# Two chained sign convolutions on eight cores: images in pairs by PSUM bank, first-layer signs by ScalarE and GpSimd, and band rows written from 28 partitions

### Which function is being tuned?

```python
def ste_sign(x): return jnp.where(x >= 0, 1, -1)

def conv(x, kernel):     # depthwise, 3x3, SAME; kernel [3, 3, 256, 1]
    return jax.lax.conv_general_dilated(ste_sign(x), ste_sign(kernel).reshape(kh, kw, 1, C * mult),
        window_strides=(1, 1), padding='SAME', feature_group_count=C, ...)

def gn(v):               # G=32 groups of 8 channels; mean and variance over H, W, 8 channels
    return ((g - m) / jnp.sqrt(s + 1e-5)).reshape(v.shape)

# x: [16, 112, 112, 256] f32
x = x + conv(gn(x), L0_conv_kernel)
x = x + conv(gn(x), L1_conv_kernel)
```

### What was edited?

- Two images of one group are one unit (a pair, 32 of them), laid out channel by channel. A matmul has 224 columns in place of 112. There are 2 PSUM slots of four banks in place of 4 slots of two banks; work on a slot is released bank by bank (four parts of two channels).
- Loads are of one pair (0.8 MB) into 19 buffers; a store is of one pair.
- Layer 0's operand holds 0 or -1, and a constant row in the matmul with the band sums makes up for it. Its values come from ScalarE (Sign, odd image) and GpSimd (subtract and multiply by 2^120, even image), and GpSimd clips both. VectorE makes them only for the first four images. VectorE also takes the image sums of images 1, 3 and 5.
- The taps of all channels are loaded to 28 partitions, so the rows with their 28 copies stand in SBUF and are stored partition by partition, one group at a time; the bands of a group replace those of two groups before. Half of the first bands is loaded from ScalarE's queue.
- Pair 1 is loaded ahead of the first bands. Warm-up matmuls have 512 columns, and four matmuls of zeros stand in the last part.

```diff
...
-BUFFERS = 7
-SLOTS = 4
-SLOT_PITCH = 128
-MEAN1_AT = W
-MEANS0_AT = W + 1
...
-WARM_UP = (45, 12, 22)
+PAIRS = ITEMS // PAIR
+GROUP_PAIRS = N // PAIR
+BUFFERS = 19
+FETCHED, DEEPER = 8, 4
+SLOTS = 2
...
+BANK_CHANNELS = 512 // SLOT_PITCH
+MEANS_CHANNEL = GROUP - BANK_CHANNELS
+PARTS = tuple(range(c, c + BANK_CHANNELS) for c in range(0, GROUP, BANK_CHANNELS))
+PLACE_AHEAD, STORE_ROWS_AHEAD = 5, 4
+FIRST_LOAD_BANDS_PAIR = 2
+WARM_UP = (26, 6, 5)
+LAST_WARM_UP = 4
+WARM_W = 512
...
+SUMS = 8
...
+DVE_SUMMED = (1, 3, 5)
...
+STEEP = 2.0 ** 120
...
-    band_rows = nc.dram_tensor("band_rows", [LAYERS * COPIES, ROW_W], FP8, kind="Internal").ap()
+    band_rows = nc.dram_tensor("band_rows", [COPIES, GROUPS, ROW_W], BYTE, kind="Internal").ap()
...
-        blocks = sb("blocks", [H, BUFFERS, BLOCK, GROUP, W], F32)
...
+        pairs = sb("pairs", [H, BUFFERS, GROUP, PAIR, W], F32)
...
+        rows = sb("rows", [COPIES, ROW_W], FP8)
+        first_tap_sums = sb("first_tap_sums", [1, 3, GROUP, LAYERS, TAPS], F32)
...
+        def pieces(p):
+            return {PAIRS - 1: GROUP // BANK_CHANNELS, PAIRS - 2: HALVES}.get(p, 1)
...
+        def place_taps(g):
+            row = rows[:, M:M + GROUP_BANDS].rearrange("r (l c d t) -> r l c d t", l=LAYERS, d=TAPS, t=PITCH)
+            for dy in range(TAPS):
+                nc.vector.tensor_scalar(row[:, :, :, :, TAPS - 1 - dy],
+                                        row_taps[:, g, :, :, dy, :].rearrange("r c l d -> r l c d"),
+                                        -4.0, None, ALU.mult, saturate=False).then_inc(taps_placed, 1)
+        def store_rows(queue, g):
+            queue.wait_ge(taps_placed, TAPS * (g + 1))
+            queue.dma_start(band_rows[:, g, :], rows[:, :].bitcast(BYTE)).then_inc(rows_stored, DMA)
+        def load_bands(queue, g, first, end, signal, partitions=range(0, H, COPIES)):
+            for h in partitions:
+                src = bass.AP(band_rows.tensor, g * ROW_W + M + 1 - h + first,
+                              [[GROUPS * ROW_W - 1, COPIES], [1, end - first]])
+                queue.dma_start(bands[h:h + COPIES, g % BAND_RING, first:end].bitcast(BYTE), src).then_inc(signal, DMA)
...
-            def store_rows(layer, c0, c1, signal):
-                sp.dma_start(
-                    band_rows[layer * COPIES:(layer + 1) * COPIES, M + c0 * BAND_ROW:M + c1 * BAND_ROW].rearrange(
-                        "r (c t) -> c r t", c=c1 - c0),
-                    tap_rows[c0:c1, layer * BAND_ROW:(layer + 1) * BAND_ROW].unsqueeze(1).broadcast_to(
-                        [c1 - c0, COPIES, BAND_ROW])).then_inc(signal, DMA)
...
+            def load(p):
+                if p >= BUFFERS:
+                    sp.wait_ge(stored[p % BUFFERS], p // BUFFERS * DMA)
+                sp.dma_start(pair(p), x[p]).then_inc(loaded[p % BUFFERS], DMA)
+            def store(p, channels):
+                sp.dma_start(out[p, :, channels, :, :], pair(p)[:, channels, :, :]).then_inc(stored[p % BUFFERS], DMA)
+            sp.dma_start(row_taps[:, :, :, :, :, :].rearrange("r g c l a b -> r (g c l a b)"),
+                         bass.AP(k.tensor, 0, [[0, COPIES], [1, CC * LAYERS * TAPS * TAPS]])
+                         ).then_inc(row_taps_loaded, DMA)
+            load(0)
+            load(1)
+            sp.wait_ge(constants_set, GAPS)
+            sp.wait_ge(rows_stored, DMA)
+            load_bands(sp, 0, 0, FIRST_BANDS, bands_loaded[0], range(0, H // 2, COPIES))
+            sp.wait_ge(first_sums_set, NEXT_SUMS)
+            sp.wait_ge(first_sums0_filled, 1)
+            load_first_sums(sp, 0, FIRST_BANDS, bands_loaded[0])
+            load(2)
...
+            for p in range(3, FETCHED):
+                load(p)
+            store_rows(sp, 1)
+            fetched = FETCHED
+            for p in range(PAIRS):
+                while fetched <= min(p + FETCHED + min((p + 1) // 2, DEEPER), PAIRS - 1):
+                    load(fetched)
+                    fetched += 1
+                for piece in range(pieces(p)):
+                    size = GROUP // pieces(p)
+                    sp.wait_ge(added, len(PARTS) * p + len(PARTS) // pieces(p) * (piece + 1))
+                    store(p, slice(piece * size, (piece + 1) * size))
+                for g in range(1, GROUPS):
+                    if g >= BAND_RING and p == store_rows_pair(g):
+                        store_rows(sp, g)
+                    if p == load_bands_pair(g):
+                        sp.wait_ge(rows_stored, DMA * (g + 1))
+                        if g >= BAND_RING:
+                            sp.wait_ge(conv1_ready, len(PARTS) * GROUP_PAIRS * (g - 1))
+                        load_bands(sp, g, 0, REGION - 1, bands_loaded[g])
+                        load_sums(sp, g)
             for b in range(BUFFERS):
...
+                sp.wait_ge(stored[b], sum(pieces(p) for p in range(PAIRS) if p % BUFFERS == b) * DMA)
...
+            def clip0(i):
+                nc.gpsimd.tensor_scalar(sign_of(0, i, slice(0, GROUP)), (compared if i % PAIR else steep)[:, :, :],
+                                        0.0, -1.0, ALU.min, ALU.max).then_inc(sign0_ready, 1)
+            def total(p):
+                pool.wait_ge(conv_sum_ready, PAIR * (p + 1))
+                if p >= SUMS:
+                    pool.wait_ge(means_ready, p - SUMS + 1)
...
+                    pool.wait_ge(conv_sum_ready, PAIR * (p + 1) + PAIR)
+                    nc.gpsimd.tensor_tensor(where, where, first, ALU.add).then_inc(totals_ready, 1)
+                else:
+                    nc.gpsimd.tensor_tensor(where, image_sums(p), first, ALU.add).then_inc(totals_ready, 1)
+            total(0)
+            for p in range(PAIRS - 1):
+                if p + SLOTS < PAIRS:
+                    even, odd = (p + SLOTS) * PAIR, (p + SLOTS) * PAIR + 1
+                    pool.wait_ge(means_taken, p + 1)
+                    if p:
+                        pool.wait_ge(sign0_ready, PAIR * p)
+                    nc.gpsimd.tensor_scalar(steep[:, :, :], item(even), minus_mean0(even), STEEP,
+                                            ALU.add, ALU.mult).then_inc(steep_ready, 1)
+                    pool.wait_ge(conv0_ready, p + 1)
+                    pool.wait_ge(steep_ready, p + 1)
+                    clip0(even)
+                    pool.wait_ge(compared_ready, p + 1)
+                    clip0(odd)
+                total(p + 1)
...
+            def sum_conv(i):
+                p = i // PAIR
+                act.wait_ge(conv0_ready, p + 1)
+                if p >= SUMS:
+                    act.wait_ge(totals_ready, p - SUMS + 1)
                 if i >= RING:
...
                     act.wait_ge(conv_sum_ready, i - RING + 1)
...
+                nc.scalar.activation(unread[1][:, i % RING, :, :], slot_of(i), ACT.Copy,
+                                     accum_out=conv_sums[:, p % SUMS, i % PAIR:i % PAIR + 1]).then_inc(conv_sum_ready, 1)
...
             def compare(i):
...
+                p = i // PAIR - SLOTS
+                act.wait_ge(means_taken, p + 1)
+                if p:
+                    act.wait_ge(sign0_ready, PAIR * p)
+                nc.scalar.activation(compared[:, :, :], item(i), ACT.Sign, bias=minus_mean0(i)).then_inc(compared_ready, 1)
...
+            act.wait_ge(idle_set, 1)
+            nc.scalar.activation(probe[:, :], idle[:, 0:1], ACT.Sign)
+            store_rows(act, 0)
...
+            act.wait_ge(constants_set, GAPS)
+            act.wait_ge(rows_stored, DMA)
+            load_bands(act, 0, 0, FIRST_BANDS, bands_loaded[0], range(H // 2, H, COPIES))
...
+            summed = SLOTS * PAIR
+            for p in range(PAIRS):
+                if p == PAIRS - 1:
+                    sum_last_conv()
+                else:
+                    for j in range(PAIR):
+                        sum_conv(p * PAIR + j)
+                sum_images(summed, summed + PAIR)
+                summed += PAIR
+                if p + SLOTS < PAIRS:
+                    compare((p + SLOTS) * PAIR + 1)
+                if p == 1:
+                    sum_images(summed, summed + PAIR)
+                    summed += PAIR
...
+            def sum_image(i):
+                dve.wait_ge(loaded[i // PAIR], DMA)
+                nc.vector.tensor_reduce(image_sum(i), item(i), AXES.XY, ALU.add, negate=True).then_inc(dve_sum_ready, 1)
...
+            def sign0(i):
+                dve.wait_ge(own_mean0_ready, i + 1)
+                nc.vector.tensor_scalar(sign_of(0, i, slice(0, GROUP)), item(i), own_mean0(i), 1.0,
+                                        ALU.is_ge, ALU.subtract).then_inc(first_sign0_ready, 1)
+            sum_image(1)
+            dve.wait_ge(constants_set, FIRST_ONES)
+            sign0(0)
+            sign0(1)
+            sum_image(3)
...
+            def take_means(p):
+                dve.wait_ge(means_ready, p + 1)
+                if p + SLOTS < PAIRS:
```

(152 more changed lines are left out.)

447 lines of the change are left out of this document (188 added, 259 removed).

### What did one profiled run look like?

The page is one execution under the profiler, slowest core; times in us unless marked ns, Lnnn a source line. Parts: engine busy times, 40 slices in busy tenths (PEclk is TensorE's granted clock), DMA queues, the critical chain, the costliest instruction groups (busy, mean ns, idle before and its releaser), DMA issues.

```text
span 250.2 us, 8514 instructions; the slowest of 8 cores (242.2 to 250.2 us)
## 1 busy us (share of the span) xinstructions
PE 191.5 (77%) x3287; PEld 188.6 (75%) x3287; DVE 170.3 (68%) x210; ACT 152.9 (61%) x313; POOL 14.9 (6%) x74
## 2 busy tenths in 40 slices
PE   7558949970003975989896987996978999999981
PEld 7558949970003975989895987995978999999980
DVE  3215957950005647698885795897767999999992
ACT  0638935710008529598875695796866899997520
POOL 4000000000000000000000000000000000000000
PEclk9758977996555696899998897999979999999998
DMA  5899970000599999999999999999998444554474
GB/s 120 179 201 228 246 194 17 17 17 14 109 235 192 206 296 354 261 257 355 315 296 386 326 307 351 283 373 325 296 313 285 131 134 131 181 185 155 134 238 153
DMA packets 10598, 55.00 MB, mean 220 GB/s; under 512 B 3278, under 2 KB 3726, under 8 KB 9102
## 3 DMA queue, kind: packets, MB, share of 16 engines
q1 hardware_dynamic: 10558, 54.45, 74.7%
HBM read 28.13 MB, written 26.31 MB: 218 GB/s over the span
## 4 chain that ended last, share of the span: by engine, by line
PE 53%; DMA 31%; issue 7%; SPq 5%; ACT 1%; DVE 1%; POOLq 0%; ACTq 0%; POOL 0%; DVEq 0%
PE slots L475 49%; DMA band_rows<-tap_rows 22%; DMA blocks<-x 9%; PE slots L455 3%; SPq L230 2%; SPq L210 1%; DVE blocks L421 1%; ACT unread L327 1%; DMA taps<-k 1%; ACT compared L341 0%; SPq L258 0%; SPq L252 0%; SPq L218 0%; SPq L207 0%; DVE tap_rows L373 0%
## 5 line engine op out<-in xcount | busy, mean ns | idle before, releaser
L475 PE MATMUL slots<-signs,bands 112*128 112x112 bf16 (+1 forms) x3072 | 179.3, 221 | 17.9 <-issue 14.9
L475 PEld LDWEIGHTS slots<-signs,bands 112*128 112x128 fp8e4 (+1 forms) x3072 | 173.2, 104 | 19.4 <-issue 19.3
L316 ACT ACTIVATE unread<-blocks 112x896 bf16<-112x896 f32 x64 | 60.2, 941 | 31.6 <-DMA blocks<-x 31.6
L421 DVE TENSOR_TENSOR blocks<-blocks,slots 112x896 f32<-112x896 f32 (+1 forms) x66 | 69.2, 1052 | 9.6 <-PE slots L475 9.4
L415 DVE SCALAR_TENSOR_TENSOR signs<-slots,blocks 112x896 bf16<-112x896 f32 x64 | 73.7, 1152 | 1.1 <-PE slots L455 1.0
L327 ACT ACTIVATE unread<-slots 112x896 bf16<-112x896 f32 x64 | 58.4, 913 | 21.2 <-PE slots L475 14.0
L403 DVE TENSOR_SCALAR signs<-compared 112x896 bf16<-112x896 bf16 x26 | 10.3, 397 | 35.4 <-ACT compared L341 28.8
L455 PE MATMUL slots<-pair_sums,averager 112*112 112x3 f32 x60 | 10.0, 237 | 29.0 <-POOL pair_sums L298 28.2
L407 DVE TENSOR_SCALAR signs<-blocks,means 112x896 bf16<-112x896 f32 x34 | 23.3, 686 | 12.5 <-ACT means L333 11.9
L455 PEld LDWEIGHTS slots<-pair_sums,averager 112*112 112x112 f32 x60 | 8.8, 188 | 29.4 <-issue 29.4
L341 ACT ACTIVATE compared<-blocks,means 112x896 bf16<-112x896 f32 x26 | 26.8, 1030 | 0.0
(11 more groups left out here) (20 smaller groups left out, 8.5 us busy)
## 6 DMA issues: line engine op xcount, KB each, us to landing
out<-blocks SPq DMA_DIRECT2D x30, 784.0 KB, 13.2
blocks<-x SPq DMA_DIRECT2D x13, 1568.0 KB, 15.9
blocks<-x SPq DMA_DIRECT2D x12, 392.0 KB, 7.7
bands<-band_rows SPq DMA_DIRECT2D x8, 222.5 KB
out<-blocks SPq DMA_DIRECT2D x2, 392.0 KB, 3.6
out<-blocks SPq DMA_DIRECT2D x4, 196.0 KB, 3.1
bands<-band_rows SPq DMA_DIRECT2D x8, 74.6 KB
band_rows<-tap_rows SPq DMA_DIRECT2D x2, 213.2 KB
```

The lines of the kernel that those rows point to most:

```text
L316: nc.scalar.activation(unread[0][:, i % RING, :, :], item(i), ACT.Copy, accum_out=image_sum(i)).then_inc(image_sum_ready, 1)
L421: nc.vector.tensor_tensor(item(i)[:, channels, :], item(i)[:, channels, :], slot(i)[:, channels, :], ALU.subtract).then_inc(added, 1)
L475: last = nc.tensor.matmul(slots[:, i % SLOTS, c, 0:W], bands[layer][:, at:at + M], signs[layer][:, i % RING, c, dx:dx + W], start=(layer = ...
```

### How long did it take before?

| what | value |
|---|---|
| time, median of 3 runs | 253.3 us (251.22, 253.3, 259.38) |
| span of the profiled execution, slowest core | 250.2 us (cores 242.2 to 250.2); no time of its own is recorded for it |
| granted TensorE clock, cores | 0.873 to 0.917 |
| TensorE matmul busy | 191.5 us (77%), 3287 matmuls |
| VectorE busy | 170.3 us (68%) |
| ScalarE busy | 152.9 us (61%) |
| GpSimd busy | 14.9 us (6%) |
| DMA | 55.00 MB, mean 220 GB/s |

### Did it help?

The edit saved 20.5% of the run time.

| kernel | median, us | runs, us |
|---|---|---|
| before | 252.26 | 250.17 to 259.38 |
| after | 200.44 | 199.02 to 203.63 |

The ratio is 0.7949, 95% interval 0.7853 to 0.8046: faster by 51.8 us. The forecast was 204 us, between 194 and 222. The profiled execution of after took 200.47 us, its slowest core 198.9 us.

The account below looks back on a forecast made before the run. The prediction took ScalarE to bound the loop at 5.5 us a pair: about 17 us to the first convolution's end, 169 of ScalarE work, 9 at the end and 6 of waits give 201, plus about 3 as device time: 204 us, between 194 and 222.

Parts of the forecast that it names:

- the early stop: Early in the kernel before, the other groups' row store holds the chain 47.23 us, the load behind it another 22.37.
- the large packets: Row store: rows lie ready on 28 partitions and go out in a few large packets, which removes the stall.
- The wide matmul: In the loop, 48 matmuls of 224 columns take about twice 2.42 us less some overhead, 4.7 us a pair.
- ScalarE as the limit: In the loop, two image sums, two convolution sums with accumulator reads and one comparison make 5.5 us a pair.
- Bands in good time: At the passage between groups, each group's bands come long before use; no size given.
- 6 us for waits: Allowance of 6 us for waits in between, within the predicted span of 201 us.
- the first convolution end at 17 us: Start of the kernel to the first convolution's end takes about 17 us, with two pairs now preceding the bands.
- 169 + 6 forecast: After the first convolution: ScalarE's remaining sums and comparisons take 169 us, and waits 6 us.
- the rest took 10 us against 9: End of the kernel: the last pair's means, bits, layer 1, add and store take some 9 us.
- 5.2 us a pair: In the loop, the DMA needs 1.6 MB a pair, 5.2 us at 307 GB/s, just below ScalarE's limit.
- VectorE was put at 5.0 us a pair: In the loop, VectorE loses the layer 0 signs; bits and adds in smaller pieces take about 5.0 us a pair.
- TensorE at half clock: Strongest way to a slower kernel: TensorE idles a little every pair, 9.4 us a pair, 326 us; slower has chance 0.02.

### Why was the prediction right, and where it was wrong?

**The main cause.** The 52 us have two large shown parts. The first is a store. The kernel before stored the later groups' rows, 1288 pieces of 339 bytes, in two DMAs with an outer count of 23 (the size of the outermost dimension that the DMA walks over). They took 47.23 us from issue to landing; while they had the 16 DMA engines to themselves these had a busy share of 0.09 and moved 15 to 17 GB/s, SyncE was held for 28.75 us by issuing them, the next image loads came behind, and TensorE stood for 24.00 us. Storing those rows as long ones from 28 partitions, with nothing else of the change, took the kernel before from 253.29 to 230.60 us; cutting the 23 into 16 and 7, with the same pieces, took it to 235.12 us. The second part is the matmul of 224 columns: with the kernel after put back to 112 columns it took 216.99 us in place of 200.44, 16.5 us more. What lies between 230.6 and 217.0 us, 13.6 us, is the rest of the change together (pairs, buffers, groupwise bands, layer 0's signs off VectorE); it was not taken apart. Each part was measured in one place of the order only: with the 339-byte pieces put back into the kernel after, where the outer count is 8, it took 207.25 us, only 6.8 us more.

**The stop and its removal: right.** The forecast put the early stop first and said that rows on 28 partitions, stored in a few large packets, remove it. That alone is 22.7 us. Its reason was the large packets; the runs show that the outer count, and with it the number of engines at work, matters more. The new outer counts alone gave 18.1 us, and at most some 4.5 us are left for the size of the pieces.

**The wide matmul: right pace, missed effect.** The forecast gave 4.7 us a pair for TensorE; it is 4.74 and 0.12 for the means. It counted no more than that, and by the pace 224 columns are worth 5 us over the loop against 112. They were worth 16.5 us, since with 112 columns TensorE also stops while the DMA engines are full: 17.7 us in all with no releaser shown (nothing that the profile names ended the wait), some 121 matmuls and their weight loads apart or a multiple of that. The two profiled executions are 19.2 us apart (218.1 and 198.9 us). The terms that the traces give add up to it: 4.7 us of pace over 31 pairs and 17.7 of stops, and 7.7 us of slower matmuls after five of the stops, less the 8.1 us of waits for bands and the 2.8 us of slow pairs after them, which only the kernel with 224 columns has. With loads and stores mostly left out the stops vanished and the same two forms differed by 3.9 us. The profile before had these stops too (11.6 us of them from 96 to 200 us), and the forecast passed them by.

**ScalarE as the limit: wrong.** The forecast made ScalarE the limit of the loop with 5.5 us a pair, by adding to each image sum and convolution sum (0.94 and 0.91 us) its accumulator read of 0.20 us. ScalarE in the kernel after:

```profile
133.37 0.95 ACT L375 ACTIVATE unread<-pairs 112x896 bf16<-112x896 f32 x1
134.21 0.20 ACT L375 ACTIVATION_READ_ACCUMULATOR unread<-pairs 112x1 f32 x1
134.30 1.03 ACT L412 ACTIVATE compared<-pairs,means 112x896 bf16<-112x896 f32 x1
135.50 0.92 ACT L387 ACTIVATE unread<-slots 112x896 bf16<-112x896 f32 x1 [0.16 <-PE slots L626]
136.31 0.19 ACT L387 ACTIVATION_READ_ACCUMULATOR unread<-slots 112x1 f32 x1
136.40 0.91 ACT L387 ACTIVATE unread<-slots 112x896 bf16<-112x896 f32 x1
```

The read begins before the sum's shown end (134.21, where the sum ends at 133.37 + 0.95 = 134.32), and so does the next operation. From start to start a sum costs 0.93 or 0.90 us, not 1.13 or 1.11, and five operations fit into the 4.86 us of TensorE. ScalarE even waits for TensorE, 14.7 us in all, 6.3 of them at the start. The trace of before showed it, from 200 to 225 us: ten image sums and ten convolution sums, five comparisons and five copies fitted into 25.0 us, where the forecast's addition gives 28.4 (10 x 1.13 + 10 x 1.11 + 5 x 1.03 + 5 x 0.16 = 28.35).

**Bands in good time: wrong.** The forecast had each group's bands come long before use. They had to be stored and loaded back behind the image traffic; one row store of after took 25.45 us from issue to landing, the next 26.98. TensorE waited for bands at all three boundaries between groups, 8.1 us, and ran two pairs at 6.14 and 6.44 us in place of 4.88 afterwards. With four band buffers and both steps a pair sooner two of the three waits went and the kernel took 197.71 us.

**Why the total came out.** By luck, in part. The loop at 5.5 us a pair was too slow by some 0.6 us, but the forecast had only 6 us for waits: 31 pairs at 4.86 us are 151 us, and the loop took 167.5, so that the bands, the slow pairs and the first pairs' chain cost some 17 us. The forecast had the first convolution end at 17 us where it ended at 21.2. From there to the last means are 167.5 us (21.3 to 188.8) against 169 + 6 forecast, the rest took 10 us against 9, and the time is 1.6 us above the span, not 3. The errors cancelled to 3.6 us. The range held, on one right cause, two wrong terms and one effect not seen.

**DMA: no limit through its loads, but a cost through its backlog.** The forecast gave the DMA 5.2 us a pair, just below ScalarE's 5.5. It moved 315 to 330 GB/s with a share of 1.01 to 1.02, which is 4.9 to 5.1 us for the 1.6 MB of a pair: no less than TensorE's 4.86. No load of images held the loop, since loads run up to 12 pairs ahead, but bands waited behind them. With seven of eight channels of most stores left out the kernel took 190.72 us, 9.7 us less, and TensorE waited 1.2 us for bands in place of 8.1.

**The other engines and the clock.** GpSimd's operations were estimated at 1 to 1.5 us and took 0.95 to 1.01. VectorE was put at 5.0 us a pair; at TensorE's pace it was busy for 12.28 of 12.50 us (75 to 87.5 us), some 4.8 us a pair, and so nearly full. TensorE at half clock, the forecast's way to a slower kernel, did not come: the mean granted clock of the slowest core is 0.96 in after, against 0.875 in before.

### What carries over to other kernels?

Look at the outer count of a DMA as well as at its bytes: with 23 the 16 engines had a share of 0.09, with 16 and 7 the same pieces cost 18 us less. Where TensorE stops with no releaser while the DMA engines are full, count its instructions: fewer, wider matmuls gave 16.5 us where their pace gives 5. And add an engine's operations by their distance from start to start in a stretch where it is full, not by their shown durations; data that must go out and come back behind a long backlog waits for both trips, 51 us at the last boundary of the kernel with bands a pair sooner.

### What did the runs show of the hardware?

TensorE's stops while the DMA engines are full were not expected. They came about every 121 matmuls with their weight loads, so some 242 instructions and the waits between them, were 0.2 to 2.9 us long in the kernel after with 112 columns, up to 4.5 us in the kernel before with wide rows, and none with the share at 0.24 or less. In the kernel after, with 224 columns, the slowest core showed none in the loop. The queue that carries instructions had 25 packets and 0.41 MB with 112 columns (packets, MB, share of 16 engines):

```profile
q8 instruction: 25, 0.41, 0.8%
```

With 224 columns it had 14 packets and 0.23 MB. Packets of 16 KB and stops one block of instructions apart fit a fetch that waits behind data; that no trace shows the fetch itself leaves this an inference, while the dependence on the DMA load is shown. The Trainium skill's page Runtime: NRT & Kernel Launch, section "Instruction fetch mechanics", has instructions come in blocks of 16 KiB, or 256 instructions, over the sequencer's own DMA queue, at a cost that is "mostly hidden". The distance of the stops agrees. If the stops are this fetch, its cost is hidden here only while the DMA engines have room: 17.7 us of it showed with them full.

After a longer stop TensorE mostly ran slowly for about a pair, at a lower granted clock: 6.14 us in place of 4.88 after 3.50 us of waiting (clock 0.77) and 6.44 after 2.49 (0.73), and 4.64 us in place of 2.56 an item after 24.00 us (0.50). After the 2.12 us at the third boundary the pair took its usual time.
